# A GNN kernel: six of the 196 groups of a phase get one of their gather columns from row-by-row fetches by SyncE

**Profiler page.** How to read it: one execution, slowest core, us unless ns; L and a number is a source line. 1 busy time by engine, 2 the same in 40 slices (tenths; PEclk the granted TensorE clock), 3 DMA queues, 4 the chain that set the end, 5 groups by cost and what they waited for, 6 DMA issues and landing times. The chain is left out here.

```text
span 4124.2 us, 69494 instructions
## 1 busy us (share of the span) xinstructions
PE 2523.5 (61%) x13352; PEld 1999.8 (48%) x13353; DVE 2368.1 (57%) x7510; ACT 1450.2 (35%) x2878; POOL 2971.6 (72%) x3137
## 2 busy tenths in 40 slices
PE   4767666666666666666666666676674444444444
PEld 3555555555455555454555545454553343443434
DVE  6776656666676566566667677676764223332323
ACT  3554434444453444444445355454541000000000
POOL 5777777776577777777567777777744777777776
PEclk7997878788897887878888798898987555555556
DMA  4222222222122222222222232323221222222221
GB/s 105 58 57 63 58 62 58 61 58 55 46 58 58 62 58 62 58 62 58 48 53 58 58 89 58 89 58 84 58 63 49 52 53 56 53 56 53 56 53 49
DMA packets 123986, 247.72 MB, mean 60 GB/s; under 512 B 51598, under 2 KB 69755, under 8 KB 123844
## 3 DMA queue, kind: packets, MB, share of 16 engines
q0 software_dynamic: 100096, 220.81, 22.6%
q10 hardware_dynamic: 23052, 24.22, 1.9%
q1 hardware_dynamic: 696, 1.20, 0.1%
HBM read 225.91 MB, written 20.12 MB: 60 GB/s over the span
## 5 line engine op out<-in xcount | busy, mean ns | idle before, releaser
L353 POOL DMA_INDIRECT ring<-xtab,idx_gat x2346 | 2224.0, 948 | 821.2 <-issue 641.9
L353 POOL DMA_INDIRECT ring<-gtab,idx_rel x782 | 740.1, 946 | 313.1 <-issue 219.7
L592 PE MATMUL bank<-ring,pe_w 128*128 x5184 | 902.4, 327 | 90.9 <-ACT pe_w L433 47.2
L592 PEld LDWEIGHTS bank<-ring,pe_w 128*128 128x128 f32 x5184 | 773.8, 229 | 235.2 <-issue 232.2
L580 PE MATMUL bank<-ident,lmask 128*128 128x128 f32 x2592 | 483.9, 316 | 531.2 <-DVE lmask L930 528.8
L592 PE MATMUL bank<-ring,lmask 128*128 x1728 | 420.3, 422 | 542.3 <-DVE lmask L1112 542.1
L421 ACT ACTIVATE relu<-bank,ad_q 128x512 f32<-128x512 f32 x648 | 445.5, 688 | 707.9 <-PE bank L580 702.6
L586 PE MATMUL bank<-ident,pt 128*128 128x128 f32 x2592 | 488.9, 318 | 329.5 <-ACT fade L428 185.7
L592 PEld LDWEIGHTS bank<-ring,lmask 128*128 128x128 f32 x1728 | 363.6, 311 | 599.0 <-issue 597.5
L580 PEld LDWEIGHTS bank<-ident,lmask 128*128 128x128 f32 x2592 | 315.8, 156 | 685.6 <-DVE lmask L930 683.1
L433 ACT COPY pe_w<-bank 128x512 f32<-128x512 f32 x648 | 380.0, 586 | 703.0 <-PE bank L586 651.5
(11 more groups left out here) (168 smaller groups left out, 1047.4 us busy)
## 6 DMA issues: line engine op xcount, KB each, us to landing
ring<-xtab,idx_gat POOLq DMA_INDIRECT x2346
gtab<-gmsg ACTq DMA_DIRECT2D x25, 512.0 KB, 2.8
ring<-gtab,idx_rel POOLq DMA_INDIRECT x782
xtab<-stage ACTq DMA_DIRECT2D x6, 423.0 KB, 4.4
xtab<-stage ACTq DMA_DIRECT2D x6, 352.5 KB, 4.3
x_nm<-in_x_dram ACTq DMA_DIRECT2D x2, 768.0 KB, 6.0
out_dram<-x_nm ACTq DMA_DIRECT2D x2, 384.0 KB
out_dram<-x_nm ACTq DMA_DIRECT2D x2, 320.0 KB
```

What stands on the lines that cost most here:

```text
L353: pool.indirect_dma_start(ring[:, g % RING, j, 0:width], None, table, bass.IndirectOffsetOnAxis(idx[:, g, j:j + 1], 0)).then_inc(s_row[g % ...
L592: last = pe.matmul(bank[:, 0:width], lhsT=weights[:, b, j, :], rhs=ring_flat[:, bass.ds(slot * (J * RW) + j * RW, width)], start=(j == 0), ...
```

**Starting point.**

| | us |
|---|---|
| median of 3 runs | 4132.44 (4130.26 to 4132.74) |
| the profiled execution, its own time | 4126.13 |
| span of its profile | 4124.2 |
| busy: GpSimd | 2971.6 (72%) |
| busy: TensorE matmul | 2523.5 (61%) |
| busy: VectorE | 2368.1 (57%) |
| busy: ScalarE | 1450.2 (35%) |

**Reference program.**

```python
def _gat_layer(h, src, dst, Ws, Wd, a_s, a_d, bias):
    xs = (h @ Ws).reshape(N, H, C); xd = (h @ Wd).reshape(N, H, C)
    e = leaky_relu(sum(xs * a_s, -1)[src] + sum(xd * a_d, -1)[dst], 0.2)
    ex = exp(e - segment_max(e, dst, N)[dst])
    alpha = ex / (segment_sum(ex, dst, N)[dst] + 1e-16)
    return segment_sum(xs[src] * alpha[:, :, None], dst, N).reshape(N, H * C) + bias

h = x
for i in range(3):
    h = _gat_layer(h, src, dst, Ws[i], Wd[i], att_s[i], att_d[i], b[i])
    if i < 2: h = relu(h)
x = layernorm(x + h)
xw = einsum('ni,rio->rno', x, W)
msg = xw[rel, src] + bias_term[rel]
gate = sigmoid(sum(msg * gw[rel], -1) + gate_bias[rel, 0])
out = layernorm(x + relu(segment_sum(msg * gate[:, None], dst, N) + x @ loop_weight))
```

**Patch.** In each phase, 6 of the 196 groups (the ones in slot 12 in every second round of the ring, from the second pair of rounds on) get only three gathers from GpSimd. Their fourth column is fetched by SyncE: in each of 26 of the 28 steps of a pair of rounds it loads five row numbers from `row_idx` into registers and issues five DMAs of one row each from the table into the buffer `column` (128 rows in all). At step 22 of the pair it waits for the 128 rows and issues one DMA that copies `column` into the slot of the ring; the step that passes the group on waits for this copy too. The loop of SyncE is now over pairs of rounds. `row_idx` is loaded at the start by four DMAs, and VectorE works out the row numbers of the last phase with one instruction.

```diff
--- before.py
+++ after.py
@@ -47,6 +47,15 @@
 RING = 14
 ITS = G // RING
 LAG_FREE = 10
+
+
+
+SLOT_ROWS = 12
+PAIRS = ITS // 2
+ROWS_STEP = 5
+ROWS_FROM = 24
+COPY_AT = RING + LAG_FREE - 2
+FETCHED = PAIRS - 1
 AD = D + 1 + 2 * H
 RW = AD + H
 AW = D + 1
@@ -95,6 +104,8 @@
         dst_e = sb("dst_e", [P, G, J])
         idx_gat = sb("idx_gat", [P, G, J], I32)
         idx_rel = sb("idx_rel", [P, G, J], I32)
+        row_idx = sb("row_idx", [FETCHED, 3, P], I32)
+        column = sb("column", [P, RW])
         w_gat = sb("w_gat", [P, L, D + 3 * H])
         wd_sb = sb("wd_sb", [P, L, D])
         ad_x = sb("ad_x", [P, NT * H * H])
@@ -201,6 +212,10 @@
         s_zero = sem("s_zero")
         s_row = [sem(f"s_row{k}") for k in range(RING)]
         s_landed = sem("s_landed")
+        s_lists = sem("s_lists")
+        s_rel = sem("s_rel")
+        s_col = sem("s_col")
+        s_copied = sem("s_copied")
         s_free = sem("s_free")
         s_p = sem("s_p")
         s_pt = sem("s_pt")
@@ -300,14 +315,39 @@
                 sp.dma_start(rows_i[k][full - G0:G1, 1, 0:E - full * GE],
                              a[full * GE:E].rearrange("(p e) -> p e", p=1)).then_inc(s_edge[k], 16)
 
+            first = (3 * RING + SLOT_ROWS) * GE + (J - 1) * P
+            for k, a in enumerate((src, et)):
+                sp.dma_start(row_idx[0:FETCHED - 1, k, :], a[first:first + (FETCHED - 1) * 2 * RING * GE]
+                             .rearrange("(i e) -> i e", e=2 * RING * GE)[:, 0:P]).then_inc(s_lists, 16)
+                last = first + (FETCHED - 1) * 2 * RING * GE
+                sp.dma_start(row_idx[FETCHED - 1:FETCHED, k, :],
+                             a[last:last + P].rearrange("(i e) -> i e", i=1)).then_inc(s_lists, 16)
+
             sp.sem_inc(s_free, RING)
             _, _, n_visits, _ = counts(sp)
 
             def follow(base, l):
 
-                def landed(it, k, missing=0):
-                    before = l * ITS * 16 * J - (l * 16 * (J - J_LAST) if k == RING - 1 else 0)
-                    sp.wait_ge(s_row[k], (it + 1) * (16 * J) + (before - missing))
+                table, width, which = (xtabs[l % 2], RW, 0) if l < L else (gtab, D, 2)
+
+                def landed(pair, step):
+
+                    it, k = step // RING, step % RING
+                    fewer = 16 * FETCHED if k == SLOT_ROWS else 16 * (J - J_LAST) if k == RING - 1 else 0
+                    count = l * (ITS * 16 * J - fewer) + 16 * J * (it + 1)
+                    if k == SLOT_ROWS and isinstance(pair, int):
+                        count -= 16 * max(0, pair - 1 + it)
+                    elif k == SLOT_ROWS:
+                        count += 16 * (1 - it)
+                    if k == RING - 1 and isinstance(pair, int) and pair == PAIRS - 1 and it == 1:
+                        count -= 16 * (J - J_LAST)
+                    per_pair = 2 * 16 * J
+                    if isinstance(pair, int):
+                        sp.wait_ge(s_row[k], pair * per_pair + count)
+                    else:
+                        sp.wait_ge(s_row[k], pair * (per_pair - 16 if k == SLOT_ROWS else per_pair) + count)
+                    if k == SLOT_ROWS and it == 1 and not (isinstance(pair, int) and pair == 0):
+                        sp.wait_ge(s_copied, pair * 16 + l * FETCHED * 16)
                     sp.sem_inc(s_landed, 1)
 
                 def free(g):
@@ -315,17 +355,43 @@
                     sp.wait_ge(s_sum, base + last + LAG_ADD)
                     sp.sem_inc(s_free, 1)
 
-                for k in range(RING):
-                    landed(0, k)
-                    if k >= LAG_FREE:
-                        free(k - LAG_FREE)
-                with sp.Fori(1, ITS - 1) as it:
-                    for k in range(RING):
-                        landed(it, k)
-                        free(it * RING + (k - LAG_FREE))
-                for k in range(RING):
-                    landed(ITS - 1, k, 16 * (J - J_LAST) if k == RING - 1 else 0)
-                    free((ITS - 1) * RING + (k - LAG_FREE))
+                def rows(at, c):
+                    n = min(ROWS_STEP, P - c)
+                    if n <= 0:
+                        return
+                    row = row_idx[at:at + 1, which, c:c + n] if isinstance(at, int) else \
+                        bass.at_runtime_partition(row_idx[0:1, which, c:c + n], at)
+                    _, got = nc.values_load_multi_w_load_instructions(
+                        row, engines=[ENG.SP], min_val=0, max_val=(NP if l < L else NP * NREL) - 1,
+                        skip_runtime_bounds_check_because="the sources are nodes of the table")
+                    for i in range(n):
+                        sp.dma_start(column[c + i:c + i + 1, 0:width], table[bass.ds(got[i], 1), 0:width]).then_inc(s_col, 16)
+
+                def pair_of_rounds(pair, fetched, more):
+                    for step in range(2 * RING):
+                        landed(pair, step)
+                        if not (isinstance(pair, int) and pair == 0 and step < LAG_FREE):
+                            free(pair * 2 * RING + (step - LAG_FREE))
+                        if fetched and step < COPY_AT:
+                            rows(pair - 1, (2 * RING - ROWS_FROM + step) * ROWS_STEP)
+                        if fetched and step == COPY_AT:
+                            sp.wait_ge(s_col, pair * (16 * P) + l * FETCHED * 16 * P)
+                            sp.dma_start(ring[:, SLOT_ROWS, J - 1, 0:width], column[:, 0:width]).then_inc(s_copied, 16)
+                        if more and step >= ROWS_FROM:
+                            if step == ROWS_FROM and fetched:
+                                sp.wait_ge(s_copied, pair * 16 + l * FETCHED * 16)
+                            rows(pair, (step - ROWS_FROM) * ROWS_STEP)
+
+                if l == 0:
+                    sp.wait_ge(s_lists, 16 * 4)
+                elif l == L:
+                    sp.wait_ge(s_rel, 1)
+                if l > 0:
+                    sp.wait_ge(s_copied, l * FETCHED * 16)
+                pair_of_rounds(0, False, True)
+                with sp.Fori(1, PAIRS - 1) as pair:
+                    pair_of_rounds(pair, True, True)
+                pair_of_rounds(PAIRS - 1, True, False)
                 for g in range(G - LAG_FREE, G):
                     free(g)
 
@@ -349,7 +415,8 @@
                 for g in range(G):
                     stand(pool, s_free, l * G + (g + 1))
 
-                    for j in range(J if g < G - 1 else J_LAST):
+                    by_rows = g % (2 * RING) == RING + SLOT_ROWS and g >= 2 * RING
+                    for j in range(J_LAST if g == G - 1 else J - 1 if by_rows else J):
                         pool.indirect_dma_start(
                             ring[:, g % RING, j, 0:width], None, table,
                             bass.IndirectOffsetOnAxis(idx[:, g, j:j + 1], 0)).then_inc(s_row[g % RING], 16)
@@ -1077,6 +1144,9 @@
                 mask_scores(0, code[0])
                 visits(Q, base, (None,) * LAG_ADD + tuple(code), l, back=False)
                 if l == 0:
+                    dve.wait_ge(s_lists, 16 * 4)
+                    dve.scalar_tensor_tensor(row_idx[:, 2, :], row_idx[:, 0, :], float(NREL), row_idx[:, 1, :],
+                                             ALU.mult, ALU.add).then_inc(s_rel, 1)
                     lists(idx_rel[:])
                     dve.drain()
                     dve.nop().then_inc(s_idx, 1)
```

**Predicted.** The prediction took GpSimd's issue of gathers to bound every phase: 4132 us less 30 us for 24 spared gathers gives 4102 us, plus 2 us for slower catching up gives 4104 us, range 4096 to 4200.

**After the run.** Change in run time: -0.6%.

| | before | changed | |
|---|---|---|---|
| median, us | 4131.7 (4 runs, 4130.26 to 4132.74) | 4106.49 (4 runs, 4106.38 to 4107.22) | ratio 0.994, 95% interval 0.9922 to 0.9957 |
| the profiled execution, us | 4126.13 | 4107.22 | |
| span of its profile, us | 4124.2 | 4105.3 | |
| gathers of GpSimd | 3128 | 3104 | 24 fewer |

The change gains 25.2 us (0.6%) by the medians.

A forecast was written before the change was run, and what follows sets the result against it.

The forecast's parts named there:

- GpSimd's issue of gathers sets the pace of every phase: On GpSimd, in all phases: a gather starts every 1.25 us, so a group of four takes 5.0 us.
- That SyncE's idle time pays for the fetches: On SyncE: row fetches take 3 to 4 us a step, fit into a group's 5.0 us and use its idle time.
- The register load of five numbers: In SyncE's fetching steps: register load and address arithmetic, priced by no row, estimated at about as much again as a row's issue.
- The way to a slower time: On SyncE: a row over 0.9 us makes steps outlast groups, so GpSimd waits for slots; about 4415 us, slower given 0.34.
- The forecast's rule: For SyncE's slow case: at 5.5 us a step, 624 steps add 0.5 us each, 312 us.
- That all 24 gathers lie on the path: On GpSimd, over four phases: all 24 spared gathers, 1.25 us each, shorten the path that sets the end by 30 us.
- the engines behind the gathers have slack: Behind GpSimd: it waits at most 0.3 us for a slot; SyncE waits 3,215 us for gathers, 138 us for TensorE's sums.
- The 2 us set aside for catching up more slowly after VectorE's table parts: After VectorE's table parts: an allowance of 2 us, added to the forecast time, for catching up more slowly.

**Why the prediction was right in direction and range, and 2.5 us short in size.**

**The main cause.** GpSimd's issue of gathers sets the pace of every phase, one gather per 1.25 us, and the change spares 24 of them. With the six columns of a phase left out of the gathers and fetched by nobody, the kernel took 4105.1 us against 4106.4 for the changed kernel and 4130.7 before, on one chip. So the gain of about 25 us comes from the sparing, and the fetches take only about 1 us off it.

**That SyncE's idle time pays for the fetches: right, but for 1 or 2 us.** The prediction put a row at 0.6 to 0.8 us and a step of five rows at 3 to 4 us beside the order keeping. SyncE's waits for gathers fell from 3,215 to 1,057 us for 3,072 rows, so a row cost 0.70 us and a step 3.5 us. With all rows fetched and no gather spared the kernel took 4131.7 us against 4130.7 before (ratio 1.0004, 0.9995 to 1.0013). The register load of five numbers, which the prediction could only guess, took 1.07 us in the median, 0.21 us a row; each further DMA in a chain started 0.43 us after the one before.

It was close. From 2420 to 2560 us, 28 groups, SyncE's waits for gathers were, before and then changed (us in total, times, longest us):

```profile
SPq L311 <- DMA ring<-xtab,idx_gat: 111.9, 27, 4.3
```

```profile
SPq L351 <- DMA ring<-xtab,idx_gat: 21.2, 17, 4.0
```

Before, the order keeping alone took 140 - 111.9 = 28 us, 1.0 us a group. A fetching step is thus 1.0 + 3.5 = 4.5 us beside a group's 5.0 us. The forecast set that 1.0 us aside unpriced, and it is two thirds of what the rows left over. Nor did SyncE finish each step before the next group had landed, as the forecast had it: in these 28 groups it waited 17 times for gathers, before 27 times. GpSimd still never waited more than 0.3 us for a slot.

**The way to a slower time: right as a mechanism, not met.** It was that a step longer than a group delays the freeing of slots. With every row fetched twice most groups for which GpSimd waited took 5.3 to 6.4 us, typically 5.9, and the kernel 4517.1 us in its one execution, 411 us more. The forecast's rule, the excess of a step times 624 steps, would give 0.9 x 624 = 562 us; the two steps of each pair of rounds that fetch nothing let SyncE catch up. An estimate with them, 24 x (26 x 5.9 + 2 x 1.0 - 138.75) with 138.75 for 111 gathers at 1.25 us, gives 400 us, near what was measured.

**That all 24 gathers lie on the path: the step that failed.** The sum was 24 x 1.25 = 30 us; measured were 25.2 us, and 24.3 us when it was measured again. The forecast held that the engines behind the gathers have slack, from totals over the span. That holds on average and not at the end of the three attention phases. There VectorE has just scaled the fourth of five parts for the next table, is behind, and goes through its visits without one more wait for a gather: in the first phase for the last 82.55 us before and 82.85 us after, and in all three phases from a point 53 to 55 us before the start of the last gather on. The sixth spared column is in group 194 of the groups 0 to 195, inside this stretch. Leaving it out let GpSimd finish earlier and then wait longer: the gaps from a phase's last gather to the next phase's first were 164.3 us in sum, against 160.4 us with everything gathered and the rows fetched beside it, and 158.1 us in the one trace of the kernel before, an execution 5.6 us below its median. With the six columns 14 groups earlier, and nobody fetching them, the kernel took 4101.3 us (4098.4 to 4101.8) against 4105.1 (4102.1 to 4106.9) with the columns where the change has them: 3.8 us from the place alone, where 3 x 1.25 = 3.75 were expected, and the sum of the gaps came back to 159.8 us. So 21 columns count, 26.2 us.

What is left between these 26.2 us and the measured 24.3 to 25.2 us has the size of what the fetches cost. Without them the kernel with the same columns spared was 1.3 us faster, with them and nothing spared it was 1.0 us slower than before, and the time from each phase's first gather to its last, added over the four phases, was 0.7 to 2.3 us longer with fetches in the traces. All three point the same way, each within the spread of the runs, and by what way a fetch delays a gather stays open. There is one more candidate. In the traces of the kernels that load `row_idx` with four more DMAs at the start, the first gather started at 36.7 to 39.6 us, and in the one trace of the kernel before at 35.65 us; whether the loads do this is not shown.

**The 2 us set aside for catching up more slowly after VectorE's table parts: not shown.** The fetches cost about this much, 1 or 2 us, but no run shows that they cost it there. The allowance also stood in for half of the 3.75 us of the lost columns, and that is luck: it made the forecast (28 us of gain) look closer than its steps were.

**Spreading the issue of DMAs, and the price of a register load.** The Trainium skill, page "Perfetto Trace Analysis", section "DMA Optimizations", holds that where descriptor generation is the bottleneck, spreading DMAs over the engines that can issue them may help. Here the trace agrees: GpSimd starts a gather every 1.25 us and is busy with it for 0.94 us, and moving 24 of 3,128 gained 25 us. It helps as far as the other engine is idle, as 4517.1 us with doubled fetches shows. The page "DMA: Bandwidth & Descriptors" of the Trainium skill, section "Latency and other measured facts", gives about 600 ns as the floor of a `tensor_load`. The traces show less for SyncE's loads of one number from SBUF: 262 ns at least, in the median 268 ns before and 443 ns in the changed kernel. For five numbers it was 521 ns at least and 1,072 ns in the median. The measurement decides.

**What to carry to other kernels.**

When an engine that issues gathers is the pace, an idle engine's queue can take a share of them, even at a far worse price. Here 128 rows cost SyncE 128 x 0.70 = 90 us to spare GpSimd 1.25 us. Count the helper's whole step, its old duties included, against the period of the loop, and look at the end of each phase for the last wait for the bottleneck engine: in this kernel the work spared behind it was worth nothing. Put the spared items ahead of that point.

**What the runs showed of the hardware.**

- A DMA of one row with its address in a register kept SyncE's queue 0.225 us in the median, like the smallest plain issue before (0.22 us), and a chain of five started 0.43 us apart. Computing the address was cheap (0.037 and 0.029 us); the register load of five row numbers, 1.07 us, was the longest single instruction of a step.
- The load of one number into a register of SyncE took 268 ns in the median before and 443 ns in the kernel that also issued the row DMAs.
- 3,072 such row DMAs, and 6,144 with doubled fetches, beside GpSimd's gathers left the median from gather to gather at 1.25 us. Over the four phases the time from first to last gather still grew by 0.7 to 2.3 us with the 3,072.
